# TensorE's order inside an attention step: each unit of maxima issued ahead of its pair of scores instead of behind it

## The chip, the cores and the metric

One core of a Trainium2 chip runs the whole program. The time of a kernel is the device time of one execution in microseconds (us), and a kernel is told by the median of its runs. The profile is of one further execution.

## What is computed

Two attention layers over x of shape 2 x 1024 x 128, each with 16 heads of width 8, each added to x after a layer norm. The second layer normalizes its queries and multiplies its result by gates before the last projection. Cut to what matters here:

```python
x = x + attn1(layernorm(x))      # q, k, v = x @ W.T + b; softmax(q k^T / sqrt(8)) v; @ Wo
x = x + attn2(layernorm(x))      # q / |q| + query_embedding, scaled; softmax; v; gates; @ Wp
w = softmax(einsum('bhsd,bzhd->bhsz', q, k))     # 1024 x 1024 for each of 2 x 16 heads, twice
h = einsum('bhsz,bzhd->bshd', w, v)
```

## The kernel before

The two layers and two batch elements make four segments, each with eight pairs of heads: 32 pairs, 0 to 31, that run one after the other. A softmax row has its maximum subtracted, so each pair needs two things.

First the **maxima**. A unit of maxima is 128 queries of one head against all 1024 keys: two products (L444, `MX<-KD,QD`, 512 columns each) into one of two double banks of PSUM, named MX, which VectorE reduces to one column of negated maxima (L833, `NM<-MX`). A pair has 16 units: eight query tiles, two heads. When all 16 are there VectorE splits them into two bf16 parts (L845 and L847, `NS`), TensorE transposes them (L490, called `turn`), ScalarE copies them to NB, and a DMA puts them into the query operand as two more rows, so that the next product comes out with the maximum already subtracted.

Second the **steps**. A pair has eight steps, one for each 128 keys. A step has four scores (L504, `RG<-QD,KD`: 128 keys by 512 queries, two heads by two halves of the queries), each in one of three banks named RG. ScalarE takes the exponential of each (L706, `PT<-RG`), and TensorE multiplies it with the values (L524, `PV<-PT,VA`, four products for each half of a step, recorded as eight) for a step that lies one or two back. The accumulated PV is copied out by ScalarE (L729, `E<-PV`) where a group of two or three pairs ends.

TensorE's order is written out by hand. While it does the steps of pair p it also does the units of maxima of the pairs p+1 and p+2, two units a step (A and B below), four steps and a pair ahead. The order in a step before is: scores 0 and 1, unit A, values, scores 2 and 3, unit B, values. I call either of these halves a half step. At step 5 (6 in pair 0) the turn stands first. A unit waits until VectorE has taken the unit two before it, since there are two double banks; the second score of a pair waits until ScalarE has taken the score two before it.

Fourteen steps of the layer change and two near the end have an **extra**: one part of the second layer's preparation (layer 1's output y, a transpose t, the products q, n, k and v, a rescale r; z at the end), eight or so products through the same two double banks, between unit A and unit B. Some extras are taken from the bank by VectorE (y, v, r, z), others by ScalarE (t, q, n, k: lines 737 to 746). The next step's unit A uses the same double bank as the extra, so it waits for whoever takes it. After pair 30's step 3 there are no units left, and the last twelve steps have scores and values alone.

## Time and profile before

| | |
|---|---|
| median of 3 runs | 727.58 us (726.57 to 728.01) |
| the profiled execution | 728.94 us, of which the span of the trace is 727.0 |
| TensorE busy | 670.6 us, 92% |
| VectorE busy | 657.2 us, 90% |
| ScalarE busy | 594.3 us, 82% |
| granted clock, mean | 0.958 of full |

A busy share says how long an engine had an instruction in flight, not whether it set the pace. Here three engines are all busy most of the time, so the pace is read from which of them follows itself without a gap, and from what ended the gaps of the others.

### The profile page before, as it was taken

What the parts mean: (1) busy time and instruction counts of PE and PEld (TensorE: products, weight loads), DVE (VectorE), ACT (ScalarE), POOL (GpSimd) and SP (SyncE); (2) the same over time, 40 slices, a digit from 0 to 9 for tenths busy, and PEclk for the clock granted to TensorE, in tenths of its full rate; (3) what the DMA queues carried; (4) which work ended last, traced back from release to release, by engine and by line L of the source; (5) the groups of instructions that cost most, each with busy time, mean ns of one, the idle gap of its engine ahead of it and who ended that gap; (6) DMA issues with size and microseconds to landing.
All of it is one profiled execution on the core that took longest, in us unless ns stands there. A gap on an engine that the chain in (4) does not pass through costs nothing.

```text
span 727.0 us, 15935 instructions
## 1 busy us (share of the span) xinstructions
PE 670.6 (92%) x6448; PEld 211.5 (29%) x6448; DVE 657.2 (90%) x777; ACT 594.3 (82%) x1127; POOL 165.3 (23%) x129
## 2 busy tenths in 40 slices
PE   4598989999999989999999989999999999999992
PEld 1231223223222324323222234332322233223332
DVE  2968989999999996899999997699999999999567
ACT  4445979999999777879999967688999999999880
POOL 4757000000001144855000113939000110000000
PEclk9655999999999999999999999999999999999997
DMA  3525210111112201015112311014311311110031
GB/s 106 184 87 182 81 45 31 58 45 42 53 47 80 75 30 45 29 42 206 58 45 85 79 45 42 16 45 154 115 53 47 109 52 46 51 48 8 14 85 29
DMA packets 28121, 48.96 MB, mean 67 GB/s; under 512 B 5013, under 2 KB 9141, under 8 KB 28049
## 3 DMA queue, kind: packets, MB, share of 16 engines
q1 hardware_dynamic: 24128, 34.92, 14.9%
q0 software_dynamic: 3920, 13.04, 5.3%
q8 instruction: 50, 0.82, 0.4%
q14 instruction: 23, 0.18, 0.1%
HBM read 31.38 MB, written 16.11 MB: 65 GB/s over the span
## 4 chain that ended last, share of the span: by engine, by line
DVE 65%; PE 28%; issue 3%; ACT 2%; DMA 1%; POOL 0%; SPq 0%; DVEq 0%; ACTq 0%
DVE NM L833 56%; PE PV L524 10%; PE RG L504 6%; PE MX L444 5%; DVE NS L845 1%; PE MX L597 1%; ACT PT L706 1%; DVE RDEN L1043 1%; DVE stats L926 1%; PE RG L635 1%; DMA X<-x 1%; DVE Z L1064 1%; DVE NS L847 1%; DMA ON<-head_sums 1%; PE MX L608 1%
## 5 line engine op out<-in xcount | busy, mean ns | idle before, releaser
L706 ACT ACTIVATE PT<-RG 128x512 f32<-128x512 f32 x1024 | 553.6, 597 | 76.2 <-PE RG L504 63.1
L833 DVE TENSOR_REDUCE NM<-MX 128x1 f32<-128x1024 f32 x512 | 586.3, 1212 | 27.0 <-PE MX L444 26.8
L524 PE MATMUL PV<-PT,VA 128*27 128x256 f32 (+2 forms) x4096 | 324.2, 391 | 0.1
L504 PE MATMUL RG<-QD,KD 50*128 50x512 bf16 x1024 | 220.1, 391 | 3.3 <-ACT PT L706 2.0
L444 PE MATMUL MX<-KD,QD 48*128 48x512 bf16 x992 | 199.8, 390 | 15.9 <-DVE NM L833 12.6
L524 PEld LDWEIGHTS PV<-PT,VA 128*27 128x27 f32 (+2 forms) x4096 | 75.9, 102 | 152.9 <-ACT PT L706 106.7
L504 PEld LDWEIGHTS RG<-QD,KD 50*128 50x128 bf16 x1024 | 54.7, 93 | 219.1 <-ACT PT L706 185.0
L444 PEld LDWEIGHTS MX<-KD,QD 48*128 48x128 bf16 x992 | 49.0, 94 | 69.4 <-DVE NM L833 29.2
L1177 POOL DMA_DIRECT2D ON<-head_sums x6 | 3.3, 549 | 276.1 <-DMA head_sums<-E 217.1
L1125 POOL TENSOR_TENSOR RN<-N,half_neg 128x64 f32<-128x64 f32 x4 | 42.2, 10562 | 7.9 <-ACT N L746 7.9
L444 PE MATMUL MX<-FK,FQ 24*128 24x512 bf16 x32 | 10.7, 562 | 9.1 <-DMA FK<-KB 6.0
L1085 POOL TENSOR_TENSOR rstd<-var,half_neg 128x8 f32<-128x8 f32 x4 | 6.7, 1670 | 39.8 <-DVE neg_mean L938 39.8
L635 PE MATMUL RG<-W,XN 128*128 128x128 f32 x16 | 5.1, 450 | 10.4 <-ACT XN L781 10.4
L781 ACT ACTIVATE XN<-X,shift,rstd 128x128 f32<-128x128 f32 x16 | 6.4, 481 | 9.2 <-POOL shift L1089 9.2
L722 ACT COPY NB<-RG 32x128 bf16<-32x128 bf16 x32 | 7.9, 246 | 5.7 <-PE RG L490 5.7
L845 DVE CAST NS<-NM 128x16 bf16<-128x16 f32 x32 | 10.7, 334 | 1.1
L490 PE MATMUL RG<-IDB,NS 128*32 128x128 bf16 x32 | 7.1, 222 | 3.7 <-DVE NS L847 2.8
L926 DVE BATCH_NORM_STATS2 stats<-X 128x6 f32<-128x128 f32 x32 | 6.7, 276 | 4.1 <-DMA X<-x 4.1
L1190 POOL TENSOR_TENSOR ONN<-ON,RDEN 128x1024 f32<-128x1024 f32 x3 | 7.1, 2363 | 14.4 <-DMA RDEN<-reciprocals 14.4
L1043 DVE RECIPROCAL RDEN<-DEN 112x512 f32<-112x512 f32 x2 | 6.7, 3350 | 3.9 <-DMA ON<-head_sums 3.9
L1165 POOL TENSOR_TENSOR X<-X,R 128x1024 f32<-128x1024 f32 x4 | 9.4, 2351 | 0.2
L729 ACT COPY E<-PV 128x512 f32<-128x512 f32 x13 | 7.6, 585 | 1.9 <-PE PV L524 1.9
(141 smaller groups left out, 281.4 us busy)
## 6 DMA issues: line engine op xcount, KB each, us to landing
QD<-q_parts SPq DMA_DIRECT2D x128, 96.0 KB
KD<-k_parts SPq DMA_DIRECT2D x128, 96.0 KB
q_parts<-QB POOLq DMA_DIRECT2D x9, 256.0 KB, 3.2
q_parts<-QB POOLq DMA_DIRECT2D x3, 768.0 KB, 7.9
k_parts<-KB POOLq DMA_DIRECT2D x9, 256.0 KB, 4.1
k_parts<-KB POOLq DMA_DIRECT2D x3, 768.0 KB, 6.2
QD<-NB SPq DMA_DIRECT2D x128, 2.0 KB
head_sums<-E SPq DMA_DIRECT2D x32, 54.0 KB
```

What stands on the lines that cost most here:

```text
L444: last = nc.tensor.matmul(double("unit", pm, qt, hh)[:, here], queries, keys, start=True, stop=True)
L504: nc.tensor.matmul(bank(place), KD[rows, i, hh, s * 128:(s + 1) * 128], QD[rows, i, hh, half * HALF:(half + 1) * HALF], start=True, stop=T ...
L524: last = nc.tensor.matmul(PV[32 * g:32 * g + VROW * n, here], VA[:, v:v + VROW * n], PT[:, step % PT_STEPS, j, here], start=(p == first an ...
L635: last = nc.tensor.transpose(to[:, t * 128:(t + 1) * 128], XN[:, 4 * n + t, :], w["ident"])
L706: nc.scalar.activation(PT[:, step % PT_STEPS, j, :], bank(place), ACT.Exp).then_inc(exp_done, 1)
L722: nc.scalar.copy(NB[:, p % 2, :], bank(turn_at(p))[0:4 * TILES].bitcast(BF16)[:, 0:128])\
L833: nc.vector.tensor_reduce(NM[:, pm % 2, c:c + 1], double("unit", pm, qt, hh), AX.X, ALU.max, negate=True)\
L845: nc.vector.tensor_copy(NS[:, u, 0:2 * TILES], NM[:, u, :]).then_inc(ns_first, 1)
L926: last = nc.vector.bn_stats(stats[:, t, :], X[:, b, t, :])
L1043: nc.vector.reciprocal(RDEN[0:LAST, here], DEN[0:LAST, here]).then_inc(last_inverse, 1)
L1125: then(nc.gpsimd.tensor_tensor(RN[:, few], N2[:, few], half_neg[:, few], ALU.pow))
L1165: nc.gpsimd.tensor_tensor(X[:, b], X[:, b], row["bo1" if layer == 1 else "bp"].unsqueeze(1) .to_broadcast([128, TILES, D]), ALU.add).then_ ...
```

## The change

In each step unit A is issued ahead of scores 0 and 1. In a step without an extra, unit B is issued ahead of scores 2 and 3. In a step with an extra the second half keeps its order: scores 2 and 3, the rest of the extra, unit B. No instruction is added or removed on any engine, and the waits go with their instructions; the orders of VectorE, ScalarE, GpSimd and the DMA queues are the same.

```diff
                     if s == turn_step(p) and p + 1 < ALL_PAIRS:
                         turn(p + 1)
+                    for unit in few[:1]:
+                        maximum(*unit)
                     scores(p, s, 0)
                     scores(p, s, 1)
-                    for unit in few[:1]:
-                        maximum(*unit)
                     values_of_step(p, s, 0)
                     if (p, s) in EXTRA:
                         wait_double("extra", p, s)
                         extra(p, s, 0)
                         extra(p, s, 1)
-                    scores(p, s, 2)
-                    scores(p, s, 3)
-                    if (p, s) in EXTRA:
+                        scores(p, s, 2)
+                        scores(p, s, 3)
                         extra(p, s, 2)
                         extra(p, s, 3)
                     for unit in few[1:]:
                         maximum(*unit)
+                    if (p, s) not in EXTRA:
+                        scores(p, s, 2)
+                        scores(p, s, 3)
                     values_of_step(p, s, 1)
```

TensorE's program before, from the turn of pair 10's step 5 on, through the extra q (L597 here) and into the first half of step 6; the L444 that stands last is the unit whose double bank ScalarE has to free:

```order
L490 MATMUL RG<-IDB,NS 32x128
L504 MATMUL RG<-QD,KD 128x512 x2
L444 MATMUL MX<-KD,QD 128x512 x2
L524 MATMUL PV<-PT,VA 27x256 x4
L597 MATMUL MX<-XNT,W 128x256 x2
L504 MATMUL RG<-QD,KD 128x512 x2
L597 MATMUL MX<-XNT,W 128x256 x2
L444 MATMUL MX<-KD,QD 128x512 x2
L524 MATMUL PV<-PT,VA 27x256 x4
L504 MATMUL RG<-QD,KD 128x512 x2
L444 MATMUL MX<-KD,QD 128x512 x2
```

The same stretch with the change (the extra's line is now 599):

```order
L490 MATMUL RG<-IDB,NS 32x128
L444 MATMUL MX<-KD,QD 128x512 x2
L504 MATMUL RG<-QD,KD 128x512 x2
L524 MATMUL PV<-PT,VA 27x256 x4
L599 MATMUL MX<-XNT,W 128x256 x2
L504 MATMUL RG<-QD,KD 128x512 x2
L599 MATMUL MX<-XNT,W 128x256 x2
L444 MATMUL MX<-KD,QD 128x512 x2
L524 MATMUL PV<-PT,VA 27x256 x4
L444 MATMUL MX<-KD,QD 128x512 x2
L504 MATMUL RG<-QD,KD 128x512 x2
```

In both halves shown without the extra between, the unit (L444) now stands ahead of the scores (L504); inside the extra the order is as it was.

TensorE's program before around the extra k (L597) of pair 11's step 1 and the first half of step 2, where a group of pairs begins and step 1's second half has no values:

```order
L597 MATMUL MX<-XNT,W 128x256 x2
L504 MATMUL RG<-QD,KD 128x512 x2
L597 MATMUL MX<-XNT,W 128x256 x2
L444 MATMUL MX<-KD,QD 128x512 x2
L504 MATMUL RG<-QD,KD 128x512 x2
L444 MATMUL MX<-KD,QD 128x512 x2
L524 MATMUL PV<-PT,VA 27x256 x4
```

And with the change:

```order
L599 MATMUL MX<-XNT,W 128x256 x2
L504 MATMUL RG<-QD,KD 128x512 x2
L599 MATMUL MX<-XNT,W 128x256 x2
L444 MATMUL MX<-KD,QD 128x512 x4
L504 MATMUL RG<-QD,KD 128x512 x2
L524 MATMUL PV<-PT,VA 27x256 x4
```

Unit B of step 1 and unit A of step 2 now follow each other, and step 2's first scores stand behind both.

## Rows read from the trace of the kernel before

**Rows 1.** The page: the chain that ended last, by engine.

```profile
DVE 65%; PE 28%; issue 3%; ACT 2%; DMA 1%; POOL 0%; SPq 0%; DVEq 0%; ACTq 0%
```

**Rows 2.** Timeline of VectorE, 115 to 153 us: start, length, instructions merged, count.

```profile
115.82 18.29 DVE L833 TENSOR_REDUCE NM<-MX 128x1 f32<-128x1024 f32 x16
...
134.45 18.18 DVE L833 TENSOR_REDUCE NM<-MX 128x1 f32<-128x1024 f32 x16
...
152.96 18.18 DVE L833 TENSOR_REDUCE NM<-MX 128x1 f32<-128x1024 f32 x16
```

**Rows 3.** Timeline of TensorE in pair 7, a step without an extra.

```profile
213.28 0.39 PE L444 MATMUL MX<-KD,QD 48*128 48x512 bf16 x2
213.60 0.63 PE L524 MATMUL PV<-PT,VA 128*18 128x256 f32 x8
214.16 0.39 PE L504 MATMUL RG<-QD,KD 50*128 50x512 bf16 x2
214.41 0.39 PE L444 MATMUL MX<-KD,QD 48*128 48x512 bf16 x2
```

**Rows 4.** Timeline of TensorE in pair 8, steps 2 and 3: a group's first pair.

```profile
222.89 1.07 PE L524 MATMUL PV<-PT,VA 128*27 128x256 f32 x16
...
224.12 0.38 PE L444 MATMUL MX<-KD,QD 48*128 48x512 bf16 x2
```

**Rows 5.** Timeline of TensorE after the extra q, to the extra n (L608).

```profile
277.90 0.39 PE L504 MATMUL RG<-QD,KD 50*128 50x512 bf16 x2
278.34 0.39 PE L444 MATMUL MX<-KD,QD 48*128 48x512 bf16 x2
...
281.44 1.06 PE L608 MATMUL MX<-W,SQ 128*128 128x16 f32 x8
```

**Rows 6.** Timeline of ScalarE: it takes the extra q from its bank.

```profile
277.17 1.11 ACT L740 ACTIVATE QT<-MX,C 128x1024 f32<-128x1024 f32 x1
```

**Rows 7.** Timeline of TensorE after the extra k, to the extra v (L602).

```profile
290.40 0.39 PE L444 MATMUL MX<-KD,QD 48*128 48x512 bf16 x2
290.62 0.38 PE L504 MATMUL RG<-QD,KD 50*128 50x512 bf16 x2
292.07 0.39 PE L444 MATMUL MX<-KD,QD 48*128 48x512 bf16 x2 [1.06 <-ACT KT L743]
...
297.80 1.16 PE L602 MATMUL MX<-W,XNT 128*128 128x128 f32 x8
```

**Rows 8.** Timeline of VectorE after the extra n, first and second time.

```profile
284.18 4.61 DVE L833 TENSOR_REDUCE NM<-MX 128x1 f32<-128x1024 f32 x4 [1.92 <-PE MX L444]
290.83 1.22 DVE L833 TENSOR_REDUCE NM<-MX 128x1 f32<-128x1024 f32 x1 [2.03 <-PE MX L444]
...
453.98 1.22 DVE L833 TENSOR_REDUCE NM<-MX 128x1 f32<-128x1024 f32 x1 [1.92 <-PE MX L444]
...
462.15 1.23 DVE L833 TENSOR_REDUCE NM<-MX 128x1 f32<-128x1024 f32 x1 [2.08 <-PE MX L444]
```

**Rows 9.** Timeline of TensorE in pair 1: the turn of step 5, then units.

```profile
95.06 0.23 PE L490 MATMUL RG<-IDB,NS 128*32 128x128 bf16 x1 [1.62 <-DVE NS L847]
...
96.80 0.61 PE L504 MATMUL RG<-QD,KD 50*128 50x512 bf16 x2
...
97.20 0.64 PE L444 MATMUL MX<-KD,QD 48*128 48x512 bf16 x2
```

**Rows 10.** Timeline of TensorE around the last unit of maxima.

```profile
677.33 0.39 PE L504 MATMUL RG<-QD,KD 50*128 50x512 bf16 x2
...
678.42 0.39 PE L504 MATMUL RG<-QD,KD 50*128 50x512 bf16 x2
```

**Rows 11.** The chain that ended last, from 676 us: its longest transfer.

```profile
697.33 4.00 DMA ON<-head_sums
```

**Rows 12.** Waits, sums over the span: waiter, releaser, us, times, longest.

```profile
DVE NM L833 <- PE MX L444: 26.8, 25, 2.5
```

**Rows 13.** Stretch by engine: busy us (count), PEclk, DMA share, GB/s.

```profile
454.07:457.49 3.42, 3.42 (x24) 0.45 (x16) 2.36 (x2) 1.23 (x3) 3.42 (x1) 0.50 0.09 32
```

## The prediction

> **What bounds the kernel now.** I read the chain that ended last first, to see which engine sets the pace: VectorE holds 65% of the span and TensorE 28% [rows 1]. Then VectorE's timeline in the pairs without extras: sixteen reductions stand in one unbroken row, and the next pair's row begins 18.51 us later (134.45 to 152.96) [rows 2]. A reduction alone is 1.21 us, so one follows another every (18.18 - 1.21) / 15 = 1.131 us, and 152.96 - 134.45 - 18.18 = 0.33 us go to the split between two pairs. VectorE has no gap there: in those pairs it is the bound, and TensorE is of interest only where it is late with a unit of maxima.
>
> TensorE's own timeline shows how near it is [rows 3]. In a half step the unit goes out at 213.28, the values 0.32 us later, the next scores 0.56 after those, and the next unit 0.25 after the scores: 1.13 us, the same pitch, since the unit waits for VectorE. Near the end, where the units run out, scores follow scores at 678.42 - 677.33 = 1.09 us [rows 10]. So TensorE and ScalarE have a few hundredths a half step in hand, and no more.
>
> Last, where VectorE does wait: 26.8 us in 25 waits for a unit of maxima, the longest 2.5 us [rows 12]. Most stand in the extras: 1.92 us after n, 2.03 after k, and the same again the second time [rows 8].
>
> **Steps without an extra: nothing.** The change alters two successions, unit to scores and scores to values. The first stands in the trace behind k: 290.40 to 290.62, 0.22 us [rows 7]. The second I take as 0.32, the same as from unit to values. With 0.56 from values to the next unit a half step needs 1.10 us, under VectorE's 1.131. A unit must be in its bank when VectorE has ended the one before, and it may start when the one before that is taken, so it has a whole reduction of 1.131 us less its own 0.4 [rows 3] in hand, in either order. What hides the later scores is the values' distance: they use exponentials of a step or two before. If that cover were gone, each half step would cost what it exceeds 1.131 by.
>
> **First steps of a group: +0.2 us.** In nine pairs the row of reductions is 18.29 instead of 18.18 us (the first row of [rows 2] is one). There step 2 holds two halves of values, and the unit behind them goes out at 224.12, 1.23 us after the values began at 222.89 [rows 4]. With the change the unit loses the scores ahead of it (0.22), but the values begin later by about as much, since ScalarE's copy of PV and the exponentials behind it have shifted. I put the sum at +0.02 a place; the ends are -0.1 (all recovered) and +0.1 (as much again), so -0.9 to +0.9 us for nine.
>
> **The start: -0.1 us.** In pair 1 TensorE waits 1.62 us at the turn [rows 9], VectorE has run dry, and the units ahead of scores gain what a pair of scores takes at half clock, 97.20 - 96.80 = 0.40 us, (these scores take 0.61 us where those of [rows 3] take 0.39), or 0.22 at full clock. I take -0.2, since only one of these gains is left when VectorE is full again. Against it stand the first steps of pair 0, where the first unit waits for VectorE with nothing of ScalarE's work issued; there I take +0.1. Ends: -0.4 and +0.3.
>
> **Extras that ScalarE takes: +0.9 us.** This is the term that decides. After q, TensorE issues scores at 277.90, and then unit A at 278.34, right behind ScalarE's copy of q (277.17 + 1.11 = 278.28) [rows 5, 6]. After k the scores go out at 290.62 and unit A at 292.07, after a wait of 1.06 us for the copy of k [rows 7]. In both places the scores are issued while TensorE would be waiting anyway. With the change A comes first and waits as before, and everything behind it waits too: the scores and their values. The scores then cost their 0.22 us behind A. What is late next: after q the extra n, now at 281.44 [rows 5], by 0.2, and with it unit B, for which VectorE stands still (1.92 us [rows 8]), so its reductions are 0.2 late, and so is k. After k another 0.22, so that the extra v at 297.80 [rows 7] is 0.4 to 0.5 late, and VectorE, which takes v, with it. VectorE follows itself from there on, and does not win it back. The other extras cost nothing: y, v and r are taken by VectorE, which is then the bound, t is over before A comes, and n's copy ends before TensorE is back at A. Twice 0.45 makes 0.9. Ends: 0.4 (one place a layer) and 1.4 (three).
>
> **The end: +0.4 us.** After the last unit the scores at 677.33 [rows 10] move behind it, by about 0.5 us with the wait for their banks, and ScalarE has that to run behind. Twelve steps follow in which ScalarE and TensorE alone set the pace, down to the last transfer of head sums at 697.33 [rows 11], which lies on the chain. I take 0.4; ends 0.2 and 0.5.
>
> **Sum.** 0 + 0.2 - 0.1 + 0.9 + 0.4 = +1.4 us. The profiled execution took 728.94 us, 727.0 of them the span and 1.94 around it, and would take 730.3. It lies 1.36 above the median of the runs, 727.58; on the median the forecast is **729.0 us**. The ends add up to -0.9 - 0.4 + 0.4 + 0.2 = -0.7 and 0.9 + 0.3 + 1.4 + 0.5 = +3.1, so 726.9 to 730.7. A difference under 0.2% (1.46 us: 726.1 to 729.0) is about what a measurement of this kernel can't tell from none; the forecast lies on that line.
>
> **Rivals.**
>
> *VectorE hides all of it.* If the delays at q and k vanish in VectorE's own queue and the end has slack, the time is 727.6 to 728. For it speaks the 65% [rows 1]; against it that VectorE stands still at just these places [rows 8]. Chance 0.13.
>
> *The granted clock drops once more.* It was 0.50 from 454.07 to 457.49 [rows 13]. The same work without the drop went from 284.18 to 290.83, 6.65 us, and with it from 453.98 to 462.15, 8.17 us [rows 8]: 1.52 us for one drop. It came in the second layer and not in the first, with the same program, so that it is near the edge there. The change puts more idle time on TensorE in one piece: at k the 1.06 us [rows 7] become about 1.4, as the scores no longer stand between. One drop more makes 728.9 or 730.5, without or with the delays; I take 730.5. Chance 0.15. The Trainium skill, "TensorE: Matmul & The Clock Gate", section "What's actually happening", says that "the default state is throttled, and activity releases the throttle"; by that rule the longer standstill speaks for such a drop, and the drop after the thin products of n agrees with it. The same rule lets the drop at 454 go away, which would bring the sum to about zero; that is in the spread below.
>
> *Faster: units were late behind scores.* If in most of the 25 waits [rows 12] the bank was free and TensorE was still busy with scores when VectorE ran dry, each would be 0.22 us shorter: at most 5.5 us, 722; with half of them, 725. It decides if the double bank is free when TensorE comes to the unit. After q and k it isn't [rows 6, 7], and inside an extra unit B has kept its place behind the scores, which is why I give it little. Chance 0.08.
>
> *Slower by much: the half step outgrows VectorE.* If scores to values or unit to scores took 0.1 us more than I think, a half step would be 1.20 us, 0.07 over VectorE's pitch; for some 16 half steps in each of the 24 pairs without much extra work, less the 0.33 of the split [rows 2], that is 16 x 0.07 - 0.33 = 0.8 us a pair and 19 us in all, 747. The 0.22 of [rows 7] speaks against it. Chance 0.04.
>
> **How the numbers follow.** The order's own cost has what is left, 0.60. Its own range is 728.1 to 729.9, and a little under half of it, 0.29, lies above 729.0. Slower by over 0.2%: 0.29 + 0.15 + 0.04 = 0.48; within 0.2%: 0.31 + 0.13 = 0.44; faster: 0.08. The range leaves out the faster rival, the far slower one, and a little on both sides of the rest: 727.3 to 731.0.
>
> **What would show it.** Right: rows of sixteen reductions of 18.18 us as before; unit A after k still right behind ScalarE's copy, with the scores 0.22 us behind it instead of 1.45 ahead; n and v later by 0.2 and 0.5 us against the extra that began the layer; TensorE's idle time before that A longer; 0.4 us more from VectorE's last reduction to the end. Wrong: rows of sixteen that are longer than 18.3 us in the pairs without extras (the half step has outgrown VectorE), or VectorE's 26.8 us of waits going down by several us, or another number of stretches at half clock.

## The result, and the profile after

| | before | after |
|---|---|---|
| median | 728.72 us (20 runs) | 731.07 us (20 runs, 725.34 to 733.43) |
| ratio after to before | | 1.0034, interval 1.0019 to 1.0050 |
| the profiled execution | 728.94 us, span 727.0 | 729.96 us, span 728.0 |
| granted clock, mean | 0.958 | 0.959 |

The change makes the kernel slower by 2.35 us in the medians; the interval goes from 1.4 to 3.6 us. The 20 runs of the kernel before that stand beside it have a median of 728.72 us, 1.14 above the three runs that the prediction started from; in five later comparisons, of 23 to 35 runs each, it was 727.43 to 728.45.

**The bound is where it was.** The chain that ended last, by engine, in the profile after (it answers to [rows 1]):

```profile
DVE 69%; PE 23%; issue 4%; ACT 2%; DMA 1%; POOL 0%; DVEq 0%; ACTq 0%
```

The timeline of VectorE over two pairs without extras (start, length, instructions, count; to be read against [rows 2]):

```profile
114.09 18.32 DVE L835 TENSOR_REDUCE NM<-MX 128x1 f32<-128x1024 f32 x16
...
132.74 18.19 DVE L835 TENSOR_REDUCE NM<-MX 128x1 f32<-128x1024 f32 x16
150.96 0.17 DVE L847 CAST NS<-NM 128x16 bf16<-128x16 f32 x1
151.17 0.17 DVE L849 TENSOR_TENSOR NS<-NM,NS 128x16 bf16<-128x16 f32 x1
151.26 4.61 DVE L835 TENSOR_REDUCE NM<-MX 128x1 f32<-128x1024 f32 x4
```

A plain pair takes 151.26 - 132.74 = 18.52 us, as before. A pair that begins a group has 18.32 in place of 18.29, and with its split the nine such rows are 0.03 us longer each: +0.27 (+0.31 by the unrounded starts).

**The standstill behind q and k.** TensorE's timeline after the extra q and after the extra k (against [rows 5 to 7]):

```profile
277.08 0.39 PE L444 MATMUL MX<-KD,QD 48*128 48x512 bf16 x2 [0.37 <-ACT QT L742]
277.31 0.38 PE L504 MATMUL RG<-QD,KD 50*128 50x512 bf16 x2
...
290.85 0.39 PE L444 MATMUL MX<-KD,QD 48*128 48x512 bf16 x2
292.52 0.39 PE L444 MATMUL MX<-KD,QD 48*128 48x512 bf16 x2 [1.28 <-ACT KT L745]
292.75 0.38 PE L504 MATMUL RG<-QD,KD 50*128 50x512 bf16 x2
```

Unit A stands right behind ScalarE's copy in both places, and the scores are 0.23 us behind it, where they were 0.44 and 1.45 ahead. The wait behind k has grown from 1.06 to 1.28. From the first reduction of pair 12 to that of pair 14 it was 26.56 + 24.06 = 50.62 us before (first layer change, full clock). The same stretch in the second layer change, pairs 20 and 21, the one that has full clock after, is 26.78 + 24.27 = 51.05 now: +0.43 in each, +0.86 in two.

The sum of VectorE's waits for units doesn't show it: it goes down, from 26.8 [rows 12] to 25.7 us.

```profile
DVE NM L835 <- PE MX L444: 25.7, 22, 2.4
```

**The end.** VectorE's last three reductions in its timeline before, and then after:

```profile
675.69 3.56 DVE L833 TENSOR_REDUCE NM<-MX 128x1 f32<-128x1024 f32 x3
```

```profile
675.96 3.60 DVE L835 TENSOR_REDUCE NM<-MX 128x1 f32<-128x1024 f32 x3
```

ScalarE's last two copies of PV in the view of the tile E (count, shortest/median/longest ns, first and last start in us), before and then after:

```profile
L729 ACT COPY E<-PV x2: 586/612/638, 693.1 to 708.3; 128x512 f32<-128x512 f32 x2
```

```profile
L731 ACT COPY E<-PV x2: 585/612/638, 693.7 to 710.3; 128x512 f32<-128x512 f32 x2
```

From the last reduction's end to the first of these two copies it is 693.1 - 679.25 = 13.8 us before and 693.7 - 679.56 = 14.1 after; by the unrounded starts 13.83 and 14.15: +0.32. At the start pair 2 takes 19.25 instead of 19.50 us: -0.25.

**What the prediction doesn't have.** VectorE splits the maxima of each pair with a cast and a subtraction (NS), 0.17 us each. The timeline of all engines in pair 18 before, of which the pair's first reductions, GpSimd's product and VectorE's cast stand here:

```profile
396.16 6.87 DVE L833 TENSOR_REDUCE NM<-MX 128x1 f32<-128x1024 f32 x6
...
413.83 2.36 POOL L1190 TENSOR_TENSOR ONN<-ON,RDEN 128x1024 f32<-128x1024 f32 x1 [5.65 <-DMA RDEN<-reciprocals]
...
415.18 1.05 DVE L845 CAST NS<-NM 128x16 bf16<-128x16 f32 x1
```

The same after:

```profile
396.91 6.87 DVE L835 TENSOR_REDUCE NM<-MX 128x1 f32<-128x1024 f32 x6
...
414.87 2.36 POOL L1192 TENSOR_TENSOR ONN<-ON,RDEN 128x1024 f32<-128x1024 f32 x1 [5.99 <-DMA RDEN<-reciprocals]
...
415.93 1.33 DVE L847 CAST NS<-NM 128x16 bf16<-128x16 f32 x1
```

The cast starts 19.02 us after the pair's first reduction in both. It ends 0.03 us after GpSimd's product ends: 415.18 + 1.05 = 416.23 against 413.83 + 2.36 = 416.19 (rounded), and 417.26 against 417.23. So the cast is as long as the product runs past its start. The product starts when its divisors RDEN have been loaded, 17.67 us after the first reduction before and 17.96 after. The same meeting can take place in pairs 10 and 26. The three casts take 0.17 + 1.05 + 0.17 = 1.39 us before and 0.54 + 1.33 + 0.40 = 2.27 after: +0.88. The Trainium skill, "SBUF — State Buffer", section "Who interferes with whom", says of VectorE in a mode that uses the pair of ports it shares with GpSimd, which a cast can enter: "Whoever issues first gets the shared pair for the whole instruction; the other fully blocks". These rows agree with that; the mode itself stands in no row.

**The clock.** Two stretches at half clock, 1.2 GHz, in the profile after, between the start and the last part from 719.9 us on, where it is half again (view by stretch: busy us and count by engine, PEclk, DMA share, GB/s):

```profile
283.00:286.40 3.40, 3.40 (x24) 0.64 (x24) 2.45 (x2) 1.16 (x3) 3.25 (x1) 0.50 0.15 47
696.00:699.40 3.40, 3.40 (x32) 0.62 (x28) 2.08 (x8) 1.90 (x4) 0.00 (x0) 0.51 0.23 69
```

Before there were two as well between the start and 716.9 us, one in pair 3 (from 95.7 us) and the one of [rows 13]. The one in pair 3 made its row 19.92 instead of 18.53 us, the one in a layer change costs 1.5 us in either order. The one at 696 us lies behind VectorE's last row: the two copies of PV above stand 16.6 us apart after and 15.2 before, 1.3 us more, and what follows them is 1.0 us shorter, where the last part at half clock begins 3.0 us later. A second profile of each kernel (below) has the kernel before's two in the same places, and the changed kernel's in both layer changes. In all profiles of this document there are 16 such stretches in the eight kernels with the old order of scores and units and 23 in the twelve with the new order, 2.0 and 1.9 each; pair 3 has one in seven of the eight and in four of the twelve.

**The sum by rows**: +0.27 for the first steps, -0.25 at the start, +0.86 behind q and k, +0.32 at the end, which is +1.20, and +0.88 for the casts: +2.1 us, beside +2.35 in the medians. The two profiled spans differ by 1.0 us only (727.0 and 728.0), since the stretches at half clock cost 1.4 and 1.5 us in the one before, 1.5 and 0.3 in the one after: 2.1 - 1.1 = 1.0.

### The profile page after: what moved, and what is told of

It reads as the page before. It is cut to its first block, busy times and chain, and to the rows that moved or that the text cites. A ratio compares the mean times of both kernels' runs of the same rounds, so it can differ in the third digit from the quotient of the medians.

```text
span 728.0 us, 15935 instructions
## 1 busy us (share of the span) xinstructions
PE 660.6 (91%) x6448; PEld 221.7 (30%) x6448; DVE 657.9 (90%) x777; ACT 595.4 (82%) x1127; POOL 165.1 (23%) x129
## 4 chain that ended last, share of the span: by engine, by line
DVE 69%; PE 23%; issue 4%; ACT 2%; DMA 1%; POOL 0%; DVEq 0%; ACTq 0%
DVE NM L835 62%; PE PV L524 8%; PE MX L444 5%; PE RG L504 4%; DVE NS L847 2%; PE MX L599 1%; ACT PT L708 1%; DVE stats L928 1%; PE RG L637 1%; DVE NS L849 1%; DMA X<-x 1%; DVE Z L1066 1%; PE MX L610 1%; PE RG L640 1%; PE MX L640 0%
## 5 line engine op out<-in xcount | busy, mean ns | idle before, releaser
L835 DVE TENSOR_REDUCE NM<-MX 128x1 f32<-128x1024 f32 x512 | 586.2, 1215 | 26.3 <-PE MX L444 25.7
L444 PE MATMUL MX<-KD,QD 48*128 48x512 bf16 x992 | 196.5, 393 | 31.0 <-DVE NM L835 23.9
L504 PE MATMUL RG<-QD,KD 50*128 50x512 bf16 x1024 | 207.8, 383 | 0.7
L444 PEld LDWEIGHTS MX<-KD,QD 48*128 48x128 bf16 x992 | 48.0, 93 | 239.0 <-DVE NM L835 187.8
L504 PEld LDWEIGHTS RG<-QD,KD 50*128 50x128 bf16 x1024 | 89.3, 94 | 47.5 <-ACT PT L708 20.0
L444 PE MATMUL MX<-FK,FQ 24*128 24x512 bf16 x32 | 10.7, 560 | 9.1 <-DMA FK<-KB 6.0
L878 DVE SCALAR_TENSOR_TENSOR QR<-MX,qbias,QB 128x512 f32<-128x512 f32 x2 | 1.5, 750 | 8.6 <-ACT QB L756 8.6
```

The source lines that it names most:

```text
L444: last = nc.tensor.matmul(double("unit", pm, qt, hh)[:, here], queries, keys, start=True, stop=True)
L504: nc.tensor.matmul(bank(place), KD[rows, i, hh, s * 128:(s + 1) * 128], QD[rows, i, hh, half * HALF:(half + 1) * HALF], start=True, stop=T ...
L835: nc.vector.tensor_reduce(NM[:, pm % 2, c:c + 1], double("unit", pm, qt, hh), AX.X, ALU.max, negate=True)\
```

## Experiments

Median of the kernel and, after the stroke, of the kernel before that ran beside it; then the ratio with its interval, which is not the quotient of the two medians.

The last column takes the granted clock out. Within a kernel the time goes with the mean clock granted in a run: 0.50 us less for each 0.001 more, by one line through the 340 runs of the five comparisons, with a level for each kernel and for the kernel before in each comparison. The column has the distance of the kernel's level from that of the kernel before, in us; it is uncertain by 0.7, and by 0.8 to 1.0 where only 5 to 9 runs stand behind it. What an order does to the clock itself isn't in it.

| | us | ratio | at one clock, us |
|---|---|---|---|
| old order behind q and k | 729.25 / 728.17 | 1.0005 (0.9981 to 1.0029) | +1.4 |
| old order around the group's copy | 730.13 / 728.17 | 1.0025 (1.0002 to 1.0048) | +2.4 |
| both, and the end | 729.12 / 728.17 | 1.0018 (0.9993 to 1.0043) | +1.4 |
| before, values first | 728.13 / 728.17 | 1.0001 (0.9978 to 1.0024) | -0.9 |
| after, product in pieces | 730.69 / 728.33 | 1.0026 (1.0002 to 1.0049) | +2.9 |
| before, GpSimd in pieces | 727.82 / 728.33 | 1.0000 (0.9975 to 1.0024) | -0.5 |
| the same, values first | 726.56 / 728.33 | 0.9984 (0.9963 to 1.0004) | -1.8 |
| before, product late | 729.87 / 728.33 | 1.0020 (0.9993 to 1.0047) | +1.9 |
| after, product held | 729.39 / 728.34 | 0.9996 (0.9969 to 1.0023) | +1.8 |
| the same, old order behind q and k | 729.55 / 728.34 | 1.0008 (0.9993 to 1.0024) | +0.9 |
| before, three operations held | 725.46 / 728.34 | 0.9964 (0.9946 to 0.9983) | -3.4 |
| the same, values first | 725.72 / 728.34 | 0.9960 (0.9946 to 0.9974) | -3.8 |
| old order around the turn | 731.35 / 727.43 | 1.0055 (1.0036 to 1.0073) | +2.6 |
| the same, and behind q and k | 729.58 / 727.43 | 1.0014 (0.9993 to 1.0036) | +1.9 |
| around the turn, and the end | 730.71 / 727.43 | 1.0056 (1.0036 to 1.0076) | +2.6 |
| all three | 729.36 / 727.43 | 1.0016 (0.9994 to 1.0038) | +1.1 |
| before once more | 728.54 / 728.45 | 1.0009 (0.9993 to 1.0025) | -0.2 |
| after once more | 730.63 / 728.45 | 1.0035 (1.0015 to 1.0055) | +1.6 |

### Undoing the change in places

In these kernels a condition chooses the old order for some steps, and all other steps have the new one:

```diff
+                    behind = EXTRA.get(later(p, s, -1), "-")[0] in ("q", "k")
+                    if not behind:
+                        for unit in few[:1]:
+                            maximum(*unit)
                     scores(p, s, 0)
                     scores(p, s, 1)
+                    if behind:
+                        for unit in few[:1]:
+                            maximum(*unit)
...
-                    if (p, s) in EXTRA:
+                    if behind or (p, s) in EXTRA:
                         scores(p, s, 2)
                         scores(p, s, 3)
...
-                    if (p, s) not in EXTRA:
+                    if not (behind or (p, s) in EXTRA):
                         scores(p, s, 2)
                         scores(p, s, 3)
```

**The old order behind q and k.**

> The changed kernel, with the old order (scores ahead of the unit, in both halves) in the one step behind each extra q and k: four steps in all. Theory A (the change costs what the scores lose at four stalls, 0.85 us; what a later copy-out of PV costs VectorE's split three times, 0.87; 0.3 in the first steps of groups; 0.35 at the end; nothing in plain steps): the time goes 0.85 us below the changed kernel, some 1.5 above the kernel before; on VectorE the row from the split behind n to the unit behind v shortens, the waits for a unit after n and k go from 2.14 and 2.29 us back to 1.92 and 2.03; the split casts at pairs 10, 18 and 26 stay long. Theory B (the time is lost to more stretches at half clock, which come with TensorE's longer standstills): the standstill behind k is short again, stretches at half clock get fewer, and the whole 2.4 us go. Theory C (each half step has become a little longer): nothing changes beyond 0.1 us.

TensorE after the extra k in this kernel:

```profile
286.09 0.39 PE L444 MATMUL MX<-KD,QD 48*128 48x512 bf16 x2
286.31 0.38 PE L504 MATMUL RG<-QD,KD 50*128 50x512 bf16 x2
287.76 0.39 PE L444 MATMUL MX<-KD,QD 48*128 48x512 bf16 x2 [1.07 <-ACT KT L752]
```

The scores are ahead of the wait again, 1.45 us ahead of the unit, and pairs 12 and 13 take 26.35 + 24.27 = 50.62 us, as before the change. This term of the prediction is shown in the rows. By the ratio A's 1.5 us over the kernel before and B's nothing can't be told apart; at one clock it is 1.4, as A has it.

**The old order from step 4 of a segment's last pair to step 1 of the next.**

```diff
+                    behind = (p % PAIRS == PAIRS - 1 and s >= 4) or (p >= PAIRS and p % PAIRS == 0 and s <= 1)
```

> The changed kernel, with the old order from step 4 of the last pair of a segment to step 1 of the next segment's first pair, so that ScalarE's copy of PV at the segment's end comes as early against VectorE's row as before. Theory A: the copy comes 6.5 us ahead of the next row of reductions as before (6.06 with the change), GpSimd's product of the loaded sums ends that much earlier, and VectorE's split casts at pairs 10, 18 and 26, 0.54, 1.33 and 0.39 us long with the change, are again 0.17, 1.05 and 0.17: 0.87 us less than the changed kernel. The waits behind n and k stay at 2.14 and 2.29 us. Rival A2 (the casts are long because GpSimd's transfers happened to land later in that one execution): the casts stay as long as with the change or vary without regard to the copy. Theory C: nothing changes.

The casts took 0.42, 1.26 and 0.17 us, so the meeting was not undone; the rows of pairs 9, 17 and 25 were 18.52 instead of 18.66. The steps were the wrong ones, as the group on the turn shows below: the copy NB of pair 8 still came 1.66 us after the first reduction of pair 10, against 1.37 in the old order and 1.80 in the new one.

**Both, and the old order at the end.**

```diff
+                    behind = (EXTRA.get(later(p, s, -1), "-")[0] in ("q", "k")
+                              or (p % PAIRS == PAIRS - 1 and s >= 4) or (p >= PAIRS and p % PAIRS == 0 and s <= 1)
+                              or (p == ALL_PAIRS - 3 and s >= 4) or p == ALL_PAIRS - 2)
```

> The changed kernel, with the old order in the steps of the first two experiments and from step 4 of pair 29 to the last unit: 24 of the 32 pairs keep the change in most of their steps. Theory A: within 0.5 us of the kernel before (0.2 more for the first steps of groups that are left, 0.1 to 0.3 less at the start), 2.1 less than the changed kernel, and the rows of sixteen reductions are 18.18 us as in both kernels. Theory C: most of the 2.4 us stays, as most half steps still have the new order. Theory B: the time hangs on the number of stretches at half clock, with this order as with any.

From the last reduction to the last copy of PV but one it was 13.83 us again, so the end's 0.32 us belong to the order there; VectorE's last row is 0.1 us longer with it, 18.42 instead of 18.31. The casts took 0.30, 0.61 and 0.61 us. At one clock the kernel is 1.4 us slower than the kernel before, where A had 0.5 at most.

### The opposite step on the kernel before

```diff
+                    held = EXTRA.get(later(p, s, -1), "-")[0] == "k"
+                    if held:
+                        values_of_step(p, s, 0)
                     for unit in few[:1]:
                         maximum(*unit)
-                    values_of_step(p, s, 0)
+                    if not held:
+                        values_of_step(p, s, 0)
```

In the step with the extra t the second half's values go ahead of unit B in the same way.

> The kernel before, and TensorE is given work that is ready where it stands still in front of a unit: behind the extra k the half step's values go ahead of unit A (which waits 1.06 us for ScalarE's copy of k), and in the step of the extra t the second half's values go ahead of unit B (which waits 1.02 us). Theory A (what stands behind a waiting unit on TensorE is what counts, and VectorE starves behind it): 0.56 us of values leave the chain at k, and some 0.37 us at t (there VectorE's release of the bank for q comes before the whole 0.56 is won), twice: 1.5 to 1.9 us less than the kernel before, and the waits of VectorE behind k and before q shorten by that. If VectorE hides it: no change.

TensorE's wait behind k fell from 1.06 to 0.50 us, and pairs 20 and 21 took 27.39 + 24.04 us where they had taken 28.09 + 24.06, both times with a stretch at half clock in pair 20: -0.7 us a layer in the rows. In the ratio nothing is seen, 1.0001; but two layers would be 1.4 us or 0.2%, which the interval holds. At one clock the kernel is 0.9 us faster, and this order gains 0.9 us, uncertain by 0.5, in the mean of the three places where it is tried here.

### The cast and GpSimd's product

**The product in four pieces, in the changed kernel.**

```diff
-                nc.gpsimd.tensor_tensor(ONN[:, :], ON[:, :], RDEN[:, :], ALU.mult).then_inc(on_ready, 1)
+                for n in range(4):
+                    here = slice(n * S // 4, (n + 1) * S // 4)
+                    last = nc.gpsimd.tensor_tensor(ONN[:, here], ON[:, here], RDEN[:, here], ALU.mult)
+                last.then_inc(on_ready, 1)
```

> The changed kernel with GpSimd's product ONN<-ON,RDEN (one operation of 128x1024, 2.36 us) issued as four of 128x256. Theory: VectorE's cast NS<-NM waits until the GpSimd operation that is under way has ended, and what the change added at pairs 10, 18 and 26 (casts of 0.54, 1.33 and 0.40 us where three undisturbed ones take 0.17 each) was this wait. Then each cast is at most 0.17 + 0.6 us, their sum falls from 2.27 to 0.5 to 1.5 us, and the time is 0.5 to 1.5 us under the changed kernel's: about +1.2 to +2.0 us against the kernel before. Rival A: the cast waits for all four pieces, since GpSimd gives nothing free between them: casts as long as before, time as the changed kernel's, +2.4. Rival B: the casts get shorter but VectorE only waits for something else instead: +2.4 too.

The timeline in pair 10, VectorE and GpSimd:

```profile
245.04 2.79 POOL L1194 TENSOR_TENSOR ONN<-ON,RDEN 128x256 f32<-128x256 f32 x4 [5.45 <-DMA RDEN<-reciprocals]
...
246.92 0.26 DVE L847 CAST NS<-NM 128x16 bf16<-128x16 f32 x1
...
247.21 0.65 DVE L849 TENSOR_TENSOR NS<-NM,NS 128x16 bf16<-128x16 f32 x1
```

The cast got in after the third piece, but the subtraction behind it then waited for the fourth, and four pieces take 2.79 us instead of 2.36. Pair 10's row was 19.89 us, longer than with one piece (19.68). Rival A is refuted, since the cast does come between the pieces. But here two VectorE instructions wait, each for one piece; in pairs 18 and 26 the cast alone waits, 0.53 and 0.68 us long. The three rows together are 59.40 us and were 59.70 in the changed kernel. The time shows no gain: 1.0026 beside 1.0034, and at one clock 2.9 us over the kernel before.

**GpSimd's long operations in pieces, in the kernel before.** Pairs 11, 13, 19 and 21 of the kernel before have casts of 1.21, 1.26, 1.21 and 1.26 us, which lie beside GpSimd's addition of the bias (X<-X,R, 2.35 us) and its subtraction QR<-QT,QB (2.13 us). The timelines of VectorE and of GpSimd in pair 13:

```profile
320.51 1.26 DVE L845 CAST NS<-NM 128x16 bf16<-128x16 f32 x1
...
319.60 2.14 POOL L1136 TENSOR_TENSOR QR<-QT,QB 128x1024 f32<-128x1024 f32 x1
```

The product, the addition and the subtractions behind QT and KT each go out in four pieces of 128x256, in the same form as above.

> The kernel before with that product, GpSimd's addition of the bias X<-X,R and the subtractions behind QT and KT (all 128x1024, 2.1 to 2.4 us) in four pieces each. Theory: VectorE's casts of 1.21, 1.26, 1.21 and 1.26 us at pairs 11, 13, 19 and 21 (0.17 undisturbed) fall to 0.2 to 0.75 us, which gives back 0.5 to 1.0 us in each of the four, and the time falls by 2 to 4 us: ratio 0.9945 to 0.997. Rival: pairs 11 and 19 have the long stalls behind them in which VectorE waits for TensorE and ScalarE anyway, so only pairs 13 and 21 give something: -1 to -2 us. Second rival: casts don't get shorter, and the time stays (0.999 to 1.001).

The casts fell to 0.24 to 0.57 us, but four subtractions took 0.60 to 0.65, and the rows of those four pairs were 0.4 to 0.5 us shorter where 0.5 to 1.0 had been expected. That is 1.8 us in the rows. The ratio was 1.0000, with an interval that holds it; at one clock only 0.5 us of it is seen.

**The same, with the values first as above.**

> The same pieces, and in the order of the kernel before with the values ahead of unit A in the step behind the extra k, and ahead of unit B in the step of the extra t. Theory: both gains add: the stall's 0.5 to 0.7 us a layer in the trace, and what the pieces give; 1 to 1.4 us below the kernel with the pieces alone, 3 to 5 us below the kernel before. Rival: the order alone came out at 1.0001 of the kernel before, so that it is nothing again: the same time as with the pieces alone.

0.9984, with 1 just inside the interval; at one clock 1.8 us faster than the kernel before, and 1.3 faster than with the pieces alone.

**The product late, in the kernel before.**

```diff
+                nc.gpsimd.memset(PAD[:, :], 0.0)
                 nc.gpsimd.tensor_tensor(ONN[:, :], ON[:, :], RDEN[:, :], ALU.mult).then_inc(on_ready, 1)
```

> The kernel before, with GpSimd filling an unused 128x512 tile ahead of the product (some 0.5 us), so that the product starts later and nothing else is moved. Theory: where the product then ends after the cast's start, the casts at pairs 10, 18 and 26 are 0.3 to 0.6 us longer (0.5 to 1.0, 1.3 to 1.6 and 0.5 to 0.9 us), and the time rises by as much: +1 to +1.5 us, ratio 1.0014 to 1.002. Rival: VectorE makes it up in the stall of the layer change and behind the groups: casts longer but the time 0 to +0.4 us.

The casts took 0.85, 0.86 and 0.43 us, the median rose by 1.5 us, and the interval still holds 1; at one clock the rise is 1.9 us. Nothing but the product's start had been moved, and the three rows are only 0.7 us longer together than in the profile before, so that the rise is more than they show.

**The product held until VectorE's split is done, in the changed kernel.**

```diff
                 pool.wait_ge(on_loaded, 32 * e + 32)
+                pool.wait_ge(ns_ready, PAIRS * (e + 1) + 3)
                 nc.gpsimd.tensor_tensor(ONN[:, :], ON[:, :], RDEN[:, :], ALU.mult).then_inc(on_ready, 1)
```

> The changed kernel with GpSimd's product ONN<-ON,RDEN held until VectorE has both instructions of its split of pairs 10, 18 and 26 behind it, so that the two can't meet. Theory: the three casts take 0.17 us each, the rows of those pairs are 19.32 us (19.68, 20.48 and 19.54 in the changed kernel), the extra y starts 0 to 0.3 us later, and the time falls by 0.8 to 1.6 us against the changed kernel: ratio to the kernel before 1.001 to 1.0025. Rival: y, which needs the product, is late by more than the casts gain, VectorE waits for TensorE behind y, and the time stays at 1.003 or more.

The timeline in pair 18, VectorE and GpSimd:

```profile
416.55 0.17 DVE L847 CAST NS<-NM 128x16 bf16<-128x16 f32 x1
...
416.76 0.18 DVE L849 TENSOR_TENSOR NS<-NM,NS 128x16 bf16<-128x16 f32 x1
416.85 3.48 DVE L835 TENSOR_REDUCE NM<-MX 128x1 f32<-128x1024 f32 x3
...
417.11 2.35 POOL L1193 TENSOR_TENSOR ONN<-ON,RDEN 128x1024 f32<-128x1024 f32 x1 [7.68 <-DVE NS L849]
```

The casts are 0.17 us and the rows of pairs 10, 18 and 26 are 19.32 (19.68, 20.48 and 19.54 without the hold). Pairs 11 and 19, where y needs the product, are 0.33 us longer. In the rows that is -1.74 + 0.66 = -1.1 us. The median is 1.05 us over the kernel before, where the changed kernel's is 2.2 to 2.4 over it; the ratio, 0.9996, has an interval that goes to 1.0023. These runs had more clock than those of the kernel before, 0.962 against 0.958 in the mean; at one clock the kernel is 1.8 us slower, as the changed kernel is (1.6).

**The hold, and the old order behind q and k.**

> The changed kernel with the old order in the step behind the extras q and k, and the product held as well. Theory, by which the stalls (0.9 us) and the meeting of cast and product (0.9 us) are most of the change's cost: only the end's 0.3, the first steps' 0.3 and the start's -0.2 are left, together 0.4 us: ratio 0.9995 to 1.0015. Rival: the cost has another source that the trace doesn't show as a longer row, and the ratio is 1.002 or more.

1.0008, with 1 in the interval: within what the theory had, and not to be told from the old order behind q and k alone.

**Three GpSimd operations held, in the kernel before**: the product as above, and

```diff
                     pool.wait_ge(xn_ready, 2 * (b + 1))
+                    pool.wait_ge(ns_ready, PAIRS * (b + 1) + 4)
                 nc.gpsimd.tensor_tensor(X[:, b], X[:, b], row["bo1" if layer == 1 else "bp"].unsqueeze(1)
...
+                pool.wait_ge(ns_ready, PAIRS * (g - B + 1) + 6)
                 then(nc.gpsimd.tensor_tensor(QR[:, :], QT[:, :], QB[:, 0, :], ALU.subtract))
```

> The kernel before with three GpSimd operations held until VectorE's split is done: the product (pairs 10, 18, 26), the addition of the bias (pairs 11, 19) and the subtraction behind QT (pairs 13, 21). Theory: all 32 casts take 0.17 us, 5.1 us less in all; pairs 13 and 21 give back 1.0 us each, 11 and 19 up to 1.0 us each, 18 some 0.9: the time falls by 2 to 4.5 us, ratio 0.994 to 0.9975. Rival: the layer change waits for TensorE and ScalarE behind pairs 11 and 19 anyway, and what is won ahead of that stall is waited there: -1 to -2 us, ratio 0.9975 to 0.999.

All casts of the kernel in the view of the tile NS (shortest/median/longest ns), which in the kernel before goes to 1257:

```profile
L845 DVE CAST NS<-NM x32: 174/175/177, 54.7 to 677.2; 128x16 bf16<-128x16 f32 x32
```

Pairs 13 and 21 take 22.98 us instead of 24.06, pairs 11 and 19 take 24.03 instead of 24.72, pair 18 19.32 instead of 20.19. The time falls by 2.9 us in the medians, 0.9964 (0.9946 to 0.9983), and by 3.4 at one clock: faster than both kernels. Pair 20 (at full clock) takes 26.92 us instead of 26.56, so that about half of what pair 19 gains ahead of the layer change's standstill is waited there, where the rival had all of it. By the rows that leaves 2 x (0.69 - 0.36 + 1.08) + 0.87 = 3.7 us, and the time agrees with it. So a cast that waits does cost time.

**The same, with the values first.**

> The same three holds, and the values ahead of unit A in the step behind the extra k and ahead of unit B in the step of the extra t. Theory: both gains add: 1 us below the kernel with the holds alone, 3 to 5 us below the kernel before, ratio 0.993 to 0.996. Rival: the order of the values gives nothing more, as it gave 1.0001 alone.

0.9960, the lowest ratio of all, and not to be told from the kernel without the values first.

### Why the product starts later

Over eight executions of each order (24 loads) the divisors RDEN landed 16.70 us after the pair's first reduction in the old order (spread 0.38) and 17.04 in the new one (0.43): 0.34 us later, with an uncertainty of 0.23. The texts below have the 21 loads of seven executions each. The load itself is issued no later: VectorE's reciprocal stands 6.79 us behind the first reduction in every kernel, and the issue 11.63 us behind it in the mean in the old order, 11.45 in the new one. So the load takes longer, 5.59 us instead of 5.06. What is later in the new order is ScalarE's copy NB, by 0.43 us, and with it the transfers that bring the next pair's operands and run into this load. In the following four kernels the old order stands in the steps around that turn:

```diff
+                    behind = (p >= PAIRS and p % PAIRS == 0 and s in (3, 4, 5))
```

> The changed kernel with the old order in steps 3, 4 and 5 of pairs 8, 16 and 24 alone, the steps ahead of and around the turn whose copy NB and loads go out while the divisors RDEN are loaded. So far the load of RDEN landed 16.65 us after the pair's first reduction in the old order and 17.06 in the new one (21 landings each, spread 0.33 and 0.46). Theory: the copy NB stands 0.43 us later in the new order (1.80 against 1.37), its transfers run further into the load of RDEN, and this makes it late. Then here NB is back at 1.37, the landings' mean is 16.4 to 16.9, and the sum of the three casts 0.5 to 1.2 us on average over the four kernels of this group (1.67 in the new order, 0.77 in the old). Time 0.3 to 1.3 us under the changed kernel's: ratio 1.0015 to 1.003. Rival: the landing depends on something else, and its mean stays at 16.9 to 17.3.

> The same and the old order in the step behind q and k. Theory and rival for the landing of RDEN as in the kernel before it. Time by the theory: the end, the first steps and the start are left, +0.3 to +0.8 us, ratio 0.9995 to 1.0015; by the rival 1.001 to 1.003.

> The old order in those three steps and at the end (pair 29 from step 4 on, and pair 30). Landing as above. From VectorE's last reduction to the last copy of PV but one 13.83 us, as before the change (14.15 with it): the end's 0.3 us. Time by the theory: 0.9 for the stalls and about 0 for the rest, ratio 1.0005 to 1.002; by the rival 1.0015 to 1.003.

> All three: the old order in the steps around those turns, behind q and k, and at the end; the new order everywhere else, that is in some 200 of 256 steps. Theory: only the first steps of groups (+0.27) and the start (-0.25) are left: within 0.1% of the kernel before, ratio 0.999 to 1.001. Rival: something in the plain steps costs as well, ratio 1.0015 or more.

The timeline from the end of pair 17's row to the cast of pair 18 in the first of them, VectorE and GpSimd:

```profile
394.83 2.36 DVE L842 TENSOR_REDUCE NM<-MX 128x1 f32<-128x1024 f32 x2 [0.26 <-PE MX L444]
...
397.52 6.87 DVE L842 TENSOR_REDUCE NM<-MX 128x1 f32<-128x1024 f32 x6
...
413.77 2.36 POOL L1199 TENSOR_TENSOR ONN<-ON,RDEN 128x1024 f32<-128x1024 f32 x1 [4.05 <-DMA RDEN<-reciprocals]
...
416.53 0.17 DVE L854 CAST NS<-NM 128x16 bf16<-128x16 f32 x1
```

NB was back at 1.37 us, the product started 413.77 - 397.52 = 16.25 us after the first reduction (17.96 in the changed kernel), and the 12 loads of the four kernels landed at 16.52 in the mean, spread 0.22. Of the twelve casts ten took 0.17 us, one 0.19 and one 0.26. So the order around this one turn moves the landing. It doesn't decide alone whether the cast meets the product: the kernel before has the old order there too, and its cast in pair 18 took 1.05 and 1.10 us in its two executions. That the transfers share the way is the likely link. The traces bear it out: in the first 4 us of the load the queue of the other transfers moved 187 KB in the mean in the old order, 265 in the new one and 176 in these four kernels, while the load took 5.06, 5.59 and 4.82 us; over the 60 loads the two go together with a correlation of 0.82. No kernel here moves those transfers alone.

The times don't follow. The first and third kernel had 1.0055 and 1.0056, more than the changed kernel, and the other two 1.0014 and 1.0016, where the theory had 1.001 or less for the last. One reason stands in the rows: the first line above. Where the order goes back to the old one VectorE waits for a unit, and the rows of pairs 9, 17 and 25 take 18.87 us instead of 18.66, +0.63 us in the three, over half of what the casts give back. With that the rows of the last kernel have some 0.5 us over the kernel before, and at one clock it is 1.1 over it; the other three are about 1 us above what their rows have, and that stays open.

### What the comparison can tell

> The kernel before, unchanged, as if it were an experiment: what the comparison gives for no change at all. If it lies within 0.999 to 1.001, the 1.0014 and 1.0016 of the kernels in which every place known to cost is in the old order again are a cost of some 1 us that isn't located yet. If it lies outside, or its interval reaches past 1.002, they are within what such a comparison scatters by.

> The changed kernel, unchanged, on the same chip and in the same call. If the casts' wait costs time as its rows say (0.9 us in the mean of 21 landings), it lies 0.5 to 1.5 us above what the kernels without that wait and with the stall had (1.0055, 1.0056 and 0.9996, in the mean 1.0036): 1.0045 to 1.006. If the wait costs nothing that the time shows, it lies at 1.0025 to 1.0045.

The kernel before against itself gives 1.0009 (0.9993 to 1.0025), and the changed kernel 1.0035, as the first time: within the 1.0025 to 1.0045 that its text had for a wait that the time doesn't show. The first result meets both conditions of its text, within 1.001 and with an interval past 1.002. So the change's cost is well measured, and by the ratios a remainder of 1.0014 or 1.0016 isn't told from nothing. At one clock the kernel before differs from itself by -0.2 us, and the changed kernel is 1.6 us slower. Its 20 runs of the first comparison stand at 730.8 us at a clock of 0.958, where the kernel before stood at 728.5 to 729.2 in the five later comparisons: 1.6 to 2.4. In its second profile the kernel before had casts of 0.17, 1.10 and 0.44 us, the changed kernel 0.38, 0.43 and 0.42: less. The stretches at half clock again came to two in each, in pair 3 and in pair 20 before, and in pairs 12 and 20 after.

Four pairs of kernels differ in the steps behind q and k alone: 1.0034 and 1.0005, 0.9996 and 1.0008, 1.0055 and 1.0014, 1.0056 and 1.0016. The mean difference is 0.0025 or 1.8 us. Four differ by the casts' wait, and by what taking it away costs elsewhere, 0.66 us in pairs 11 and 19 by the hold and 0.63 in pairs 9, 17 and 25 by the turn (changed and held, changed and turn, and both with the old order behind q and k): 1.0034 and 0.9996, 1.0005 and 1.0008, 1.0034 and 1.0055, 1.0005 and 1.0014: a mean of 0.0001. Each interval is some 0.0022 to either side, so that a mean of four such differences is uncertain by about 0.0016, 1.2 us: the first is a cost beyond that, the second is consistent with nothing and with the 0.4 us that the rows leave (1.1 for the casts less 0.65). At one clock the first is 0.8 us, uncertain by 0.5, beside 0.86 in the rows, and the second -0.3, uncertain by 0.65: these kernels don't show what the casts' wait alone costs in the changed kernel.

## Why the prediction was wrong

It said 729.0 us and a range up to 731.0; the median was 731.07.

**Steps without an extra: nothing.** Right: 18.52 us a pair in both, and TensorE as near behind VectorE as before.

**First steps of a group, the start, the extras, the end.** Forecast +0.2, -0.1, +0.9, +0.4, in sum +1.4; the rows have +0.27, -0.25, +0.86, +0.32, in sum +1.20. The extras were the term that decides, for the reason given: the scores that had been issued while TensorE stood still are now behind the unit that waits. Putting the old order back there gave back 0.43 us a layer in the rows, and in the time 0.8 us at one clock in the mean of the four differences (1.8 by the ratios). Of the first steps and the start the sizes fit, and the reasons given for them weren't tested.

**"Sum. 0 + 0.2 - 0.1 + 0.9 + 0.4 = +1.4 us"** is the step that failed: it lacks a term. TensorE's order sets when a turn is copied, with it transfers run later and, as is likely, hold up the load that starts GpSimd's product, for which VectorE's cast has to wait. The prediction followed the units and the scores, and of the split counted only the 0.33 us between two pairs. By the two profiles this term was +0.88; put through the loads' landings (a cast ends 2.46 us after the landing, and takes 0.17 at least), the three casts of an execution sum to 0.88 us in the mean of 24 loads in the old order and to 1.61 in the new one, +0.7. That the cast waits for the product, and that the order around the turn moves the product, is shown. That the time is longer by just this is not: taking the wait away in the new order cost 0.6 us elsewhere each time and didn't shorten the time by anything that could be told from nothing. With the term the rows sum to 1.9, of a cost that was 2.35 and 2.2 us in the medians of two comparisons and 1.6 to 2.4 at one clock.

**"on the median the forecast is 729.0 us".** This is the other step that failed, and the larger part: 1.14 of the 2.07 us by which the forecast missed are the base that the sum was put on. Three runs had a median of 727.58, twenty 728.72. The profiled execution, 728.94, was the better base of the two that stood there, and the prediction passed over it.

**The rivals.** *VectorE hides all of it*: refuted, the standstill grew by what was forecast. *The granted clock drops once more*: refuted as a count; there are two stretches at half clock in the profile before and two in the profile after, two and two in the second profiles, and 2.0 and 1.9 in the mean of all. They moved, from pair 3 to the layer changes above all, and ahead of the end they cost 1.4 to 1.5 us each, as forecast, so that a single execution can't be read without taking them off. At one clock the change costs 1.6 to 2.4 us, so the clock isn't the cause. The rule of the Trainium skill that the prediction quoted ("TensorE: Matmul & The Clock Gate", section "What's actually happening") spoke for more of them; these profiles show about as many. *Faster*: refuted; the waits' sum fell by 1.1 us and not by 5.5, and the time rose. *The half step outgrows VectorE*: refuted by 18.52.

## What to carry to other kernels

A unit that waits for a slow reader should have behind it in the queue only what can wait too: work that is ready belongs ahead of it. And where one engine is the bound, every instruction of it that can be blocked by a neighbour counts, the 0.17 us ones above all: look at the longest of each group of instructions and not at its median, since such a wait stands in the instruction's own length and in no view of waits. Holding three GpSimd operations back until the short cast was over gained 2.9 us here, more than any order of TensorE's work. And where runs scatter with the granted clock, compare them at the same clock: by its ratio, 0.9996, the held product looked 2 us better than it is at one clock.

## What was not expected of the hardware

- VectorE's cast and, behind it, its subtraction from SBUF to SBUF wait for a GpSimd operation that is under way: casts of 1.05 to 1.33 us instead of 0.17 that end 0.03 us after the GpSimd operation. Reductions out of PSUM don't: three of them took the usual 3.48 us beside the held product. When GpSimd's operation was cut into four, VectorE came in between two pieces, and the subtraction then waited 0.48 us for the next (0.65 instead of 0.17).
- The stretches at half clock don't always fall on the same places, and a kernel's 20 runs spread by some 9 us (723.6 to 732.6 before) where the rows of plain pairs repeat to 0.01 us. Most of that spread goes with the mean granted clock: the scatter of the 340 runs about their kernels' levels is 2.1 us, and 1.0 us once 0.50 us for each 0.001 of clock is taken off.
